# Weight chunks of a graph-attention and ternary feed-forward kernel, each fetched as two transfers of 64 partitions

### Which function is being tuned?

```python
def reference(x, src, dst, edge_type, weights...):      # x is 96 x 1024, f32
    h = _layernorm(x)
    q = h @ wq.T + bq;  k = h @ wk.T + bk;  v = h @ wv.T + bv
    q2 = (q @ wiq.T + biq).reshape(96, 16, 64).transpose(1, 0, 2)
    k2 = (k @ wik.T + bik).reshape(96, 16, 64).transpose(1, 0, 2)
    v2 = (v @ wiv.T + biv).reshape(96, 16, 64).transpose(1, 0, 2)
    mask = _build_mask(edge_index, edge_type, edge_type_weights)   # 3072 edges
    attn = softmax(q2 @ k2.T / 8 + mask)
    x = x + (attn @ v2) @ wo.T + bo
    x_int = clip(round(_layernorm(x) / scale), -127, 127)
    return x + (x_int * scale) @ (ternary_weight - 1).T + bias     # int32, 1024 x 1024
```

### What was edited?

SyncE fetches partitions 0 to 63 and 64 to 127 of each chunk by a transfer each, one right after the other, both on the slot's semaphore. All that read a chunk wait for 32 counts in place of 16. D is 64 and P is 128.

```diff
-                if g < PROJ:
-                    sp.dma_start(slots[:, g % SLOTS, :], w_proj[g // T, g % T]).then_inc(landed[g % SLOTS], 16)
-                else:
-                    sp.dma_start(slots[:, g % SLOTS, :].bitcast(I32),
-                                 w_ternary[g - PROJ]).then_inc(landed[g % SLOTS], 16)
+                for rows in (slice(0, D), slice(D, P)):
+                    if g < PROJ:
+                        sp.dma_start(slots[rows, g % SLOTS, :], w_proj[g // T, g % T, rows, :]).then_inc(
+                            landed[g % SLOTS], 16)
+                    else:
+                        sp.dma_start(slots[rows, g % SLOTS, :].bitcast(I32),
+                                     w_ternary[g - PROJ, rows, :]).then_inc(landed[g % SLOTS], 16)
...
-                pool.wait_ge(landed[g % SLOTS], 16 * (g // SLOTS + 1))
+                pool.wait_ge(landed[g % SLOTS], 32 * (g // SLOTS + 1))
...
-                act.wait_ge(landed[g % SLOTS], 16 * (g // SLOTS + 1))
+                act.wait_ge(landed[g % SLOTS], 32 * (g // SLOTS + 1))
...
-                pe.wait_ge(landed[g % SLOTS], 16 * (g // SLOTS + 1))
+                pe.wait_ge(landed[g % SLOTS], 32 * (g // SLOTS + 1))
...
-                dve.wait_ge(landed[g % SLOTS], 16 * (g // SLOTS + 1))
+                dve.wait_ge(landed[g % SLOTS], 32 * (g // SLOTS + 1))
```

### Where does the old version spend its time?

How to read it: one execution, slowest core, us unless ns; L and a number is a source line. 1 busy time by engine, 2 the same in 40 slices (tenths; PEclk the granted TensorE clock), 3 DMA queues, 4 the chain that set the end, 5 groups by cost and what they waited for, 6 DMA issues and landing times.

```text
span 119.4 us, 4748 instructions
## 1 busy us (share of the span) xinstructions
PE 102.7 (86%) x2125; PEld 93.5 (78%) x2125; DVE 56.1 (47%) x137; ACT 40.9 (34%) x117; POOL 19.3 (16%) x33
## 2 busy tenths in 40 slices
PE   3999999897988979796979998992898995999880
PEld 1459989797978969796969897991796895998780
DVE  0634924414504690880006800069796835244862
ACT  4015321524322425122213476552121422771340
POOL 4005300303002920000000022221433000000200
PEclk9999999999999999999999999999999999999999
DMA  3899999999999999999999999999961000000003
GB/s 101 249 373 420 419 408 413 402 410 405 412 402 408 406 409 404 405 409 404 410 405 412 405 409 405 410 405 412 409 272 52 0 5 0 5 0 5 0 5 132
DMA packets 10323, 35.27 MB, mean 295 GB/s; under 512 B 1408, under 2 KB 1792, under 8 KB 10304
## 3 DMA queue, kind: packets, MB, share of 16 engines
q1 hardware_dynamic: 10160, 34.94, 74.4%
q10 hardware_dynamic: 144, 0.04, 0.1%
HBM read 34.58 MB, written 0.39 MB: 293 GB/s over the span
## 4 chain that ended last, share of the span: by engine, by line
PE 80%; DVE 7%; issue 7%; ACT 2%; POOL 1%; DVEq 0%; POOLq 0%
PE proj_ps L392 63%; PE mid L374 5%; DVE w_sum L685 3%; PE mid L456 2%; PE mid L545 2%; PE mid L421 2%; PE mid L430 1%; PE mid L479 1%; PE mid L439 1%; DVE x_sum L689 1%; PE turn_ps L446 1%; DVE res L742 1%; PE mid L529 1%; DVE stat L723 1%; ACT att L311 1%
## 5 line engine op out<-in xcount | busy, mean ns | idle before, releaser
L392 PE MATMUL proj_ps<-act_t,slots 128*64 128x96 f32 x768 | 35.0, 247 | 3.4 <-issue 3.4
L392 PE MATMUL proj_ps<-xn_t,slots 128*64 128x96 f32 x768 | 35.0, 247 | 2.6 <-issue 2.3
L392 PEld LDWEIGHTS proj_ps<-act_t,slots 128*64 128x64 f32 x768 | 32.9, 137 | 4.5 <-issue 4.3
L392 PEld LDWEIGHTS proj_ps<-xn_t,slots 128*64 128x64 f32 x768 | 32.7, 137 | 4.2 <-issue 3.7
L296 ACT ACTIVATE act_t<-proj_ps,small_sb 128x96 f32<-128x96 f32 x24 | 8.2, 340 | 25.2 <-PE proj_ps L392 25.2
L608 DVE COPY_PREDICATED winner<-att 96x384 f32<-96x384 uint32 x12 | 9.3, 773 | 8.2 <-ACT att L304 7.4
L392 PE MATMUL proj_ps<-out_t,slots 128*64 128x96 f32 x256 | 11.5, 246 | 1.2 <-DVE base L715 1.2
L392 PEld LDWEIGHTS proj_ps<-out_t,slots 128*64 128x64 f32 x256 | 10.9, 137 | 1.4 <-issue 1.4
L296 ACT ACTIVATE qk<-proj_ps,small_sb 128x96 f32<-128x96 f32 x16 | 5.4, 340 | 18.2 <-PE proj_ps L392 18.2
L685 DVE TENSOR_REDUCE w_sum<-slots 128x8 f32<-128x1024 f32 x8 | 9.5, 1207 | 0.0
L595 DVE TENSOR_TENSOR dst_hot<-const_sb,edges_f 128x576 bf16<-128x576 f32 x4 | 3.0, 759 | 12.6 <-PE mid L421 10.9
(11 more groups left out here) (107 smaller groups left out, 98.1 us busy)
## 6 DMA issues: line engine op xcount, KB each, us to landing
slots<-in_w_proj SPq DMA_DIRECT2D x56, 512.0 KB, 15.4
slots<-in_w_ternary SPq DMA_DIRECT2D x8, 512.0 KB, 15.5
x<-in_x SPq DMA_DIRECT2D x2, 192.0 KB, 3.0
x_t<-in_x_turned SPq DMA_DIRECT2D x1, 384.0 KB, 15.6
out<-res SPq DMA_DIRECT2D x2, 192.0 KB, 1.9
const_sb<-in_const SPq DMA_DIRECT2D x1, 160.5 KB, 4.2
edges_sb<-in_edges SPq DMA_DIRECT2D x1, 36.0 KB, 5.8
small_sb<-in_small ACTq DMA_DIRECT2D x1, 34.5 KB, 3.1
```

Of the source, the lines that this page charges most:

```text
L392: mm = nc.tensor.matmul(proj_ps[c:c + D, g % 2, 0:N], slots[:, g % SLOTS, k * P + c:k * P + c + D], operand[:, k, :], start=(k == 0), stop ...
```

### How long did it take before?

| what | before |
|---|---|
| time, median (lowest to highest) | 121.54 us (120.59 to 121.75) |
| profiled execution: its time / its span | 121.27 us / 119.4 us |
| TensorE matmul busy | 102.7 us, 86% |
| TensorE weight load busy | 93.5 us, 78% |
| DVE, ScalarE, GpSimd busy | 56.1, 40.9, 19.3 us |
| granted TensorE clock | 1.000 |
| DMA packets, bytes | 10323, 35.27 MB |
| issue to landing of a weight chunk, median | 15.4 us |
| TensorE's share of the chain of work that ended last | 80% |

### Faster or slower?

Slower: a run takes 23.1% more time than it did.

The kernel takes 150.41 us after the change (median of 4 runs, 148.14 to 153.36), against 121.06 us before (4 runs, 120.40 to 121.75): a ratio of 1.231, 95% interval 1.221 to 1.241. A ratio and its interval compare the fast runs alone (here 148.14 and 150.15 us after the change), so it can differ from the ratio of the medians. The profiled execution took 150.15 us, with a span of 148.4 us.

A forecast was written before the change was run, and what follows sets the result against it. The prediction took the chunk stream into half the partitions as the bound: 7.4 us to the first chunk + 126 of stream at 2.0 us a chunk + 1 + 7.85 + 1.9 = 144 us. It forecast 145 us, range 121 to 180.

The forecast's parts named there:

- DMA and TensorE run close to each other: Before the change, full DMA engines need 1.29 us a chunk and TensorE 1.36 us, never waiting for weights.
- More issues and small packets cost next to nothing: SyncE's 64 added issues, about 0.43 us each, stay under 1.29 us a chunk; small packets fit if under 0.07 us.
- At worst a half takes as long as a whole chunk did: In the chunk stream: 2.58 us a chunk, last chunk landing at 171 us, kernel 181 us.
- if engines drift apart, 2.0 us a chunk: In the chunk stream: some engines write one half while others write the other; likeliest case with a cost, 144 us.
- The end follows the last chunk: conversion, priming and 6.35 us: After the last chunk lands: about 1.5 us of conversion and priming, then 6.35 us as before.
- The sum had 144 us: Whole kernel at 2.0 us a chunk: 7.4 + 126 + 1 + 7.85 + 1.9 us.
- TensorE's own time stays as it is: TensorE's matmul work was put at 1.36 us a chunk; no term allowed for it to grow.
- The rival, no change because halves take data at full rate: Chunk stays near 1.3 us, TensorE stays the bound, kernel takes 121.5 us; chance of within 1% 0.37.
- What the start of the old trace offered: Early transfers: x on 96 partitions at 343 GB/s per full share, mixed ones 156; weak evidence of engines waiting at the target.

### Why was the prediction right, and where a step of it missed?

The main cause: a block of partitions 0 to 63 takes data at half the rate of all 128. With only this half of the later chunks being fetched, the full DMA engines moved 204 GB/s, against 407 with transfers of 128 partitions (64 to 127 alone wasn't measured). The changed kernel fetches one half after the other and moved 244 to 248 GB/s from 12 to 72 us and 304 to 314 later; at that rate TensorE and DVE wait for chunks, and the kernel takes 150.4 us in place of 121.1. With each chunk split into even and odd partitions instead, two transfers of 64 partitions again, it took 121.1 us.

Point by point:

- **DMA and TensorE run close to each other, 1.29 and 1.36 us a chunk.** Right. A rate that fell to 248 GB/s, 2.1 us a chunk, made the DMA the bound at once: TensorE already waited 0.5 us for the second chunk.
- **More issues and small packets cost next to nothing.** Right for the time, though an issue was taken at 0.43 us and took 0.60. Two, 1.2 us, are well inside the 2.1 us of a chunk here, but would be barely inside the 1.29 us of a stream at full rate. Split by columns, with as many transfers, the kernel took 122.6 us, 1.1% above the one before, of a loss of 23%.
- **At worst a half takes as long as a whole chunk did; if engines drift apart, 2.0 us a chunk.** Both rates are seen. The worst case is the stream on one half, 1.29 us for 256 KB. In the alternating stream chunk 50 landed at 109.15 us, (109.15 - 8.3) / 50 = 2.02 us a chunk, with 8.3 for the first chunk (its second issue at 2.7 us and 5.6 to landing). But 2.0 was a pick between the two bounds that no trace gave, so that it fits is luck, and that engines drift apart isn't shown. The rate stood near 248 GB/s up to about 72 us, then rose within some 4 us to 301.
- **The end follows the last chunk: conversion, priming and 6.35 us.** This step failed. The last of GpSimd's chunks was converted from 128.98 us on, but TensorE came to priming (its first products with the converted weights) only at 138.3, so the last chunks had slack. The end hung on chunk 50, which DVE sums before it copies the values: landed at 109.15 us, then 39.2 us of work to the end of the span at 148.4, and 1.8 to the time: 150.2 us. The sum had 144 us because 13 later chunks and a short tail stood where a long tail belongs. The two errors nearly cancel: that the time came so close is in part luck, and the range of 121 to 180 us reached from no change to the worst case.
- **TensorE's own time stays as it is.** Taken for granted, and wrong by a few us. Its unexplained waits went from 5.7 to 10.3 us. Its granted clock fell to 0.62 in the stretch 64 to 68 us, right after a stretch of 4 us in which it was busy for 1.12 us, and to 0.79 on the mean from 96 to 120 us. From the copy of the values to the end the work took 2.3 us longer, 1.2 of it in one chunk at a granted clock of 0.50, after 7.6 us of waiting.
- **The rival, no change because halves take data at full rate.** Refuted by the 248 GB/s of the changed kernel and the 204 GB/s of the lower half alone, both at a full DMA share. It would have been right for a split into even and odd partitions.

What the start of the old trace offered (x on 96 partitions at 343 GB/s per full share) was only weak evidence and remains so; the split by columns had a slow start as well (288 GB/s from 6 to 9 us). The Trainium skill's page "SBUF — State Buffer", section "Door 1: The DMA port swizzle", has 16 ports for 128 partitions, of which 0 to 63 reach 8. It states 196 GB/s measured for partitions 0 to 63 and an asymptote near 218; the 204 here lies between them. No run here sees a port: the rates agree with this mechanism and don't show it.

Open: why the alternating stream moves 20% more than the stream on one half at first, and what lifts the rate later. With one extra transfer to 8 rows at the start the rate stayed at 238 to 247 GB/s from 12 us on (165.2 us); with one to 16 rows it rose to 329 (151.0 us). This may point to how far engines stand apart, but with one run each, and without a measurement of which engine writes where, it stays a guess. Also open: partition p is always filled from row p of a chunk, so each split changes which rows are read at a time as well as which partitions are written, and no run separates the two.

### What carries over to other kernels?

If the stream is near its bound, cut a transfer by columns, or into partitions that alternate, and not into partitions 0 to 63 and 64 to 127: here the split into these blocks cost 23%, the others 1% and nothing. Other blocks weren't tried. Count the issues too: a transfer of 64 partitions took SyncE 0.60 us to issue, where one of 128 took as little as 0.43. A DMA share of 1.0 doesn't tell that the stream is healthy; divide bytes by it, or look at the time of one packet. When a stream slows, look for the first consumer in program order that waits for it, here a sum on DVE in front of an unrelated copy, and count the tail from there.

### What did the runs show that was not expected?

- **The split into halves is no full serialization.** The Trainium skill's page "SBUF — State Buffer" says, in the section "Can I just issue two DMAs to hit both halves?", that two concurrent transfers on the two halves gained 6% over one. Here, one behind the other on one queue, they gained 22% over the stream on one half (248 against 204 GB/s) and later 54% (314). The Trainium skill's page says there too that only one transfer over all 128 partitions reaches all the ports. Here transfers of every second partition reached 367 to 386 GB/s and the time of before, and the measurement decides.
- **TensorE's unexplained waits differ between the kernels.** The page of the profile lists 17 packets of instructions (0.28 MB) in every kernel here, and in the kernel before nearly all of these waits come after 125 or 126 matmul records, or after twice as many. They sum to 5.7 us before, 7.1 with the split by columns, 10.3 in the changed kernel, 14.3 with the extra transfer to 8 rows, 15.6 with one half alone, up to 4.3 us each, and 1.5 us with even and odd partitions, where a transfer landed 5.1 us after its issue, against 17.5 in the changed kernel. A likely reading is that TensorE waits there for instructions fetched through the same busy engines. Two kernels speak against a simple rule: with the halves of two chunks at a time a transfer landed after 22.5 us, yet these waits sum to 6.9 us, and with the extra transfer to 16 rows to 7.5. Both waited longer for weights (29.6 and 15.8 us), which can hide them. No run isolates the cause.
- **The split into even and odd partitions gains and loses.** It had 4 us fewer of those waits. It lost them to DVE's wait of 4.1 us for a chunk, behind a SyncE that was hardly ahead of the stream (16 issues in 10.93 us), and to a granted clock of 0.86 from 72 to 96 us. Its equal time is a sum of such effects, not the absence of any.
